# Score buffers by kind of work in an attention stage, and another chain of steps in expert routing

### Which function is being tuned?

```python
# attention: 16 heads of 8
h = rmsnorm(layernorm(x), norm_w); q, k, v = h @ Wq, h @ Wk, h @ Wv
q_phi, k_phi = taylor(q @ Wqf), taylor(k @ Wkf)       # [1, x, x_i*x_j]
lin = linear_attention_causal(q_phi, k_phi, v)        # y / (z + 1e-6)
win = softmax(q k^T / sqrt(8), 64 tokens back) @ v
x = x + layernorm(x) + concat([lin, win]) @ Wout
# experts (E = 8, hidden 512), before and after an RWKV layer
route = softmax(hn @ router_w + router_b); best = argmax(route)
y = silu(hn @ w1[best][:, :512]) * (hn @ w1[best][:, 512:]) @ w2[best]
x = x + y * max(route)
```

### Which lines change?

In attention, PSUM is now six one-bank slots. The two parts of a unit always take banks 0-1 and 2-3. Jobs of preparation and finishing take bank 4 or 5 in turn, the maxima both. Jobs that filled two banks (qk, norm, back) are split into one-bank jobs, and some stand elsewhere in the list. q, k and the second k have loading semaphores of their own; the first loads of batch 0 are in the order second k, q, then k, and batch 0's units wait for the first two. GpSimd's scales for the last two groups move behind units of batch 0. In routing, tile counts come from integer bit operations, several copies and products are gone, the product with the tile number goes to GpSimd, and the lane comparison is two instructions in place of 32.

```diff
-    jobs = [("feat", 0, 0, 0), ... ("qk", 0, 0, 0), ("turn", 1, 0, 0), ("k2", 0, 0, 0), ("qk", 1, 0, 0), ("k2", 1, 0, 0), ("v", 0, 0, 0)]
+    opening = [("feat", 0, 0, 0), ... ("proj", 0, 0, 0), ("proj", 0, 1, 0), ("turn", 1, 0, 0), ("proj", 0, 2, 0), ("proj", 1, 0, 0), ...]
+    jobs = [(*job, k % 6) for k, job in enumerate(opening)]
+    side = [4]
+    def extra(kind, b, n):
+        jobs.append((kind, b, n, 0, side[0]))
+        side[0] = 9 - side[0]
...
-            jobs += [("unit", b, n, 0), ("unit", b, n, 1)]
-            if b == 0 and n < 4:
-                jobs += [("max", 0, 2 * n, 0), ("max", 0, 2 * n + 1, 0)]
+            jobs += [("unit", b, n, 0, 0), ("unit", b, n, 1, 2)]
...
+            if n in (1, 3) and behind:
+                for half in range(2):
+                    extra("norm", b - 1, n - 1 + half)
+            if n == 2 + late and ahead:
+                extra("proj", b + 2, 0)
+                extra("proj", b + 2, 1)
...
+            if b == 0 and 2 <= n < 8:
+                jobs += [("max", 0, m, 0, 4) for m in ((n - 2,) if n < 6 else (2 * n - 8, 2 * n - 7))]
             if n >= 8 and after:
-                jobs.append(("max", b + 1, n - 8, 0))
+                jobs.append(("max", b + 1, n - 8, 0, 4))
-    return [(*job, k % SLOTSC) for k, job in enumerate(jobs)]
...
-        sc = ctx.enter_context(nc.psum_tensor("scores", [P, SLOTSC, 1024], F32))
+        sc = ctx.enter_context(nc.psum_tensor("scores", [P, 6, T], F32))
...
+            store_all(0)
+            sp.wait_ge(stored[0], SPLIT)
+            load_k2(0)
+            load_q(0)
+            sp.wait_ge(k2_loaded[0], LOADED)
+            sp.wait_ge(q_loaded[0], LOADED)
+            sp.wait_ge(pads_s, 1)
+            load_k(0)
+            sp.wait_ge(k_loaded[0], LOADED)
+            store_all(1)
...
-            for g in range(3, len(GROUPS)):
-                scales(g)
+                if (kind, b, a) == ("unit", 0, 1) and n in (4, 7):
+                    scales(3 if n == 4 else 4)
...
-                        pe.wait_ge(qk_loaded[u], LOADED * (b // 2 + 1))
+                        pe.wait_ge(q_loaded[u], LOADED * (b // 2 + 1))
                         pe.sem_inc(pe_go, 1)
-                        pe.wait_ge(k2_loaded[u], LOADED // 2 * (b // 2 + 1))
+                        pe.wait_ge(k2_loaded[u], LOADED * (b // 2 + 1))
...
-            ch.link(V.tensor_copy(tot[:].rearrange("p e t -> p (e t)"), cnt_ps[:, 1, 0:E * NT]))
-            ch.link(V.tensor_tensor(place[:], count[:].unsqueeze(2).broadcast_to([P, E, NT]),
-                                    steps[:].unsqueeze(1).broadcast_to([P, E, NT]), ALU.is_gt))
-            ch.link(V.tensor_reduce(tiles[:], place[:], AX.X, ALU.add))
+            ch.link(V.tensor_scalar(over[:], count[:], float(P - 1), None, ALU.add))
+            ch.link(V.tensor_scalar(over[:], over[:], -P, None, ALU.bitwise_and))
+            ch.link(V.tensor_copy(tiles[:], over[:]))
...
+            ch.link(V.tensor_copy(slot[:], slotf[:]))
+            ch.link(V.tensor_scalar(slot[:], slot[:], P - 1, None, ALU.bitwise_and))
+            V.tensor_copy(lane[:], slot[:])
...
-            V.tensor_tensor(intile[:, :, 0, :], intile[:, :, 2, :], tileno[:].unsqueeze(2).broadcast_to([P, NT, SLOTS]),
-                            ALU.mult).then_inc(tile_s, 1)
-            ch.link(V.tensor_reduce(lane[:], reached[:], AX.X, ALU.add))
-            ch.link(V.scalar_tensor_tensor(lane[:], lane[:], -float(P), slotf[:], ALU.mult, ALU.add))
-            for t in range(NT):
-                at = V.tensor_scalar(atlane[:, t, :], lanes[:], lane[:, t:t + 1], None, ALU.is_equal)
-                if t % TPB == TPB - 1:
-                    at.then_inc(tile_s, 1)
+            for lo in range(0, NT, HALVES):
+                V.tensor_tensor(atlane[:, lo:lo + HALVES, :], lanes[:].unsqueeze(1).broadcast_to([P, HALVES, P]),
+                                lane[:, lo:lo + HALVES].unsqueeze(2).broadcast_to([P, HALVES, P]), ALU.is_equal)\
+                    .then_inc(tile_s, 1)
...
+            nc.gpsimd.tensor_tensor(intile[:, :, 0, :], intile[:, :, 2, :], tileno[:].unsqueeze(2).broadcast_to([P, NT, SLOTS]),
+                                    ALU.mult).then_inc(lane_s, 1)
```

More of the change, by code:

```diff
@@ L27 @@
 NEG = -1.0e30
-SLOTSC = 3
 E = 8
@@ L123, in plan @@
+    jobs = [(*job, k % 6) for k, job in enumerate(opening)]
[3 more added lines that the diff above has]
+        side[0] = 9 - side[0]
     for b in range(B):
-        before, after, ahead = b > 0, b + 1 < B, b + 2 < B
+        behind, after, ahead = b > 0, b + 1 < B, b + 2 < B
         for n in range(UNITS):
-            jobs += [("unit", b, n, 0), ("unit", b, n, 1)]
-            if b == 0 and n < 4:
-                jobs += [("max", 0, 2 * n, 0), ("max", 0, 2 * n + 1, 0)]
[L129 to L144, removed]
-            if n >= 8 and after:
-                jobs.append(("max", b + 1, n - 8, 0))
@@ L147, in plan @@
-    jobs += [("norm", B - 1, 0, 0), ("norm", B - 1, 1, 0), ("back", B - 1, 0, 0), ("out", B - 1, 0, 0)]
-    return [(*job, k % SLOTSC) for k, job in enumerate(jobs)]
+            jobs += [("unit", b, n, 0, 0), ("unit", b, n, 1, 2)]
+            late = 0 if behind else 1
+            if n == 0 and behind:
+                extra("negmax", b, 0)
+            if n == late and ahead:
+                extra("turn", b + 2, 0)
+            if n in (1, 3) and behind:
+                for half in range(2):
+                    extra("norm", b - 1, n - 1 + half)
@@ new lines, in plan @@
+            if n == 2 + late and ahead:
+                extra("proj", b + 2, 0)
+                extra("proj", b + 2, 1)
+            if n == 4 + late:
+                if ahead:
+                    extra("proj", b + 2, 2)
+                if after:
+                    extra("v", b + 1, 0)
+            if n == 5 and behind:
+                extra("back", b - 1, 0)
+                extra("back", b - 1, 1)
+            if n == 7 and behind:
+                extra("out", b - 1, 0)
+            if b == 0 and 2 <= n < 8:
+                jobs += [("max", 0, m, 0, 4) for m in ((n - 2,) if n < 6 else (2 * n - 8, 2 * n - 7))]
@@ L151, in build_attention @@
+            if b == 0 and n == 8:
+                extra("negmax", 0, 0)
+            if n >= 8 and after:
+                jobs.append(("max", b + 1, n - 8, 0, 4))
+    for kind, count in (("norm", 4), ("back", 2), ("out", 1)):
+        for n in range(count):
+            extra(kind, B - 1, n)
+    return jobs
 def build_attention(nc, x_tiles, norm_w, Wq, Wk, Wv, Wqf, Wkf, Wout, X, ident, identb, mv, rstd, stats, half):
@@ L227, in build_attention, with wide @@
         block = ctx.enter_context(nc.Block())
+        def wide(bank):
+            return sc[:, bank:bank + 2, :].rearrange("p a t -> p (a t)")
         def unit_no(b, n):
@@ L254, in store, with store_all, load @@
                         sp.dma_start(parts_dram[n, b, m], parts[:, u, n, part]).then_inc(stored[u], 16)
-            def store_qk(b):
-                sp.wait_ge(qk1_s, b + 1)
+            def store_all(b):
                 for n in range(2):
+                    sp.wait_ge(part1_s, 3 * b + n + 1)
                     store(b, n, 0)
-                sp.wait_ge(qk_split, b + 1)
-                for n in range(2):
+                    sp.wait_ge(parts_s, 3 * b + n + 1)
                     for part in range(1, PARTS):
                         store(b, n, part)
-            def store_k2(b):
-                sp.wait_ge(k21_s, b + 1)
+                sp.wait_ge(part1_s, 3 * b + 3)
                 store(b, 2, 0)
-                sp.wait_ge(k2_split, b + 1)
+                sp.wait_ge(parts_s, 3 * b + 3)
                 for part in range(1, PARTS):
                     store(b, 2, part)
-            def load(b, n, dst, loaded, issued):
+            def load(b, n, dst, loaded):
                 src = parts_dram[n, b].rearrange("m (d x h) t -> x (m d) (h t)", x=2, h=NP)
@@ L315, in _ @@
                         .then_inc(wo_s, 16)
-            sp.wait_ge(pads_s, 1)
[L317 to L324, removed]
+            store_all(0)
[4 more added lines that the diff above has]
+            sp.wait_ge(q_loaded[0], LOADED)
+            sp.wait_ge(pads_s, 1)
+            load_k(0)
+            sp.wait_ge(k_loaded[0], LOADED)
+            store_all(1)
+            sp.wait_ge(stored[1], SPLIT)
+            load_k2(1)
+            load_q(1)
+            sp.wait_ge(pads_s, 2)
+            load_k(1)
             for b in range(B):
@@ L399, in _ @@
                     sel.then_inc(masked_s, 1)
+                if (kind, b, a) == ("unit", 0, 1) and n in (4, 7):
+                    scales(3 if n == 4 else 4)
+                if (kind, b, n, a) == ("unit", 0, 9, 1):
+                    ch.link(nc.gpsimd.tensor_scalar(shift[:], mv[:, :, 0], -1.0, None, ALU.mult))
+                    ch.link(nc.gpsimd.tensor_tensor(shift[:], shift[:], rstd[:], ALU.mult))
```

(110 more changed lines are left out.)

137 lines of the change are left out of this document (62 added, 75 removed).

### Where does the old version spend its time?

How to read it: one execution, slowest core, us unless ns; L and a number is a source line. 1 busy time by engine, 2 the same in 40 slices (tenths; PEclk the granted TensorE clock), 3 DMA queues, 4 the chain that set the end, 5 groups by cost and what they waited for, 6 DMA issues and landing times. The chain is left out here.

```text
span 929.2 us, 23354 instructions
## 1 busy us (share of the span) xinstructions
PE 707.4 (76%) x9043; PEld 495.6 (53%) x9043; DVE 497.9 (54%) x1108; ACT 408.0 (44%) x577; POOL 402.1 (43%) x654
## 2 busy tenths in 40 slices
PE   3179798988888889985729999913997626999970
PEld 2033545454544455554619999911444625999970
DVE  6964445544554443516575555513897765555532
ACT  1047576767675757780113333302573112333320
POOL 4664151514242425333015666524895403666630
PEclk9669999999999999996559999965998556999995
DMA  4885343444343432003551111121000051111216
GB/s 127 181 187 143 71 135 68 138 85 124 79 133 71 141 72 40 8 3 123 173 77 41 44 45 43 39 75 37 0 1 0 2 90 25 44 44 44 44 30 181
DMA packets 66251, 69.84 MB, mean 75 GB/s; under 512 B 11552, under 2 KB 60320, under 8 KB 63840
## 3 DMA queue, kind: packets, MB, share of 16 engines
q1 hardware_dynamic: 59856, 57.81, 25.4%
q0 software_dynamic: 4992, 10.27, 4.4%
q10 hardware_dynamic: 1296, 0.27, 0.2%
HBM read 37.61 MB, written 30.70 MB: 74 GB/s over the span
## 5 line engine op out<-in xcount | busy, mean ns | idle before, releaser
L397 POOL TENSOR_SCALAR_AFFINE_SELECT prob<-prob 128x256 f32<-128x256 f32 x256 | 103.7, 421 | 220.9 <-ACT prob L449 218.9
L449 ACT ACTIVATE prob<-scores 128x768 f32<-128x768 f32 (+1 forms) x192 | 164.7, 883 | 74.8 <-PE scores L590 73.9
L1120 PE MATMUL ffn_up<-ffn_xTs,ffn_w1c 128*128 128x128 f32 x1248 | 155.8, 279 | 1.0 <-DVE ffn_xTs L1091 1.0
L1120 PEld LDWEIGHTS ffn_up<-ffn_xTs,ffn_w1c 128*128 128x128 f32 x1248 | 149.0, 195 | 1.5 <-issue 1.5
L639 PE MATMUL acc<-prob,vpad 128*32 128x64 f32 (+4 forms) x3072 | 129.3, 298 | 13.1 <-issue 11.8
L1031 POOL DMA_INDIRECT ffn_xt<-ffn_xn_dram,tokens x78 | 75.9, 973 | 97.2 <-SPq L997 74.1
L1066 ACT ACTIVATE ffn_sa<-ffn_up 128x512 f32<-128x512 f32 x78 | 46.6, 597 | 156.1 <-PE ffn_up L1120 156.1
L560 DVE TENSOR_REDUCE mx<-scores 128x8 f32<-128x1024 f32 x64 | 78.0, 1223 | 68.5 <-PE scores L620 67.8
L1042 POOL DMA_INDIRECT y_dram<-ffn_yo,tokens x78 | 76.8, 985 | 81.6 <-DVE ffn_yo L1076 81.6
L1131 PE MATMUL ffn_y_ps<-w2s,ffn_hgT 128*128 x624 | 90.0, 287 | 4.3 <-DVE ffn_hgT L1102 2.0
L590 PE MATMUL scores<-qs,k2s 48*128 48x256 bf16 (+3 forms) x512 | 69.7, 312 | 29.8 <-DMA ks<-parts_dram 22.6
(11 more groups left out here) (222 smaller groups left out, 1095.8 us busy)
## 6 DMA issues: line engine op xcount, KB each, us to landing
parts_dram<-parts SPq DMA_DIRECT2D x144, 128.0 KB, 1.9
k2s<-parts_dram SPq DMA_DIRECT2D x16, 384.0 KB, 4.7
qs<-parts_dram SPq DMA_DIRECT2D x16, 384.0 KB, 4.8
ks<-parts_dram SPq DMA_DIRECT2D x16, 384.0 KB, 4.6
ffn_xn_dram<-xn SPq DMA_DIRECT2D x8, 516.0 KB, 9.7
w1s<-in_L_ffn_w_dram SPq DMA_DIRECT2D x8, 512.0 KB, 8.2
w2s<-in_L_ffn_w_dram SPq DMA_DIRECT2D x8, 256.0 KB, 8.3
yg<-y_dram SPq DMA_DIRECT2D x8, 256.0 KB, 6.1
```

Source lines behind the costliest of these rows:

```text
L397: sel = nc.gpsimd.affine_select(out=m, in_=m, compare_op=ALU.is_ge, fill=0.0, base=0, pattern=[[0, 2], [1, P]], channel_multiplier=-1)
L449: nc.scalar.activation(prob[:, n % RP, a, :].rearrange("p (h n) -> p h n", h=2)[:, :, 0:w], ps.rearrange("p (h n) -> p h n", h=2)[:, :, 0: ...
L1120: mm = nc.tensor.matmul(up[:, s % 2, a, P * k:P * k + P], w1c[:, s % 2, a, P * k:P * k + P], xT[:, s % R, :], start=True, stop=True)
```

### What were the times without the change?

| | before |
|---|---|
| median of 3 runs | 923.71 us (918.34 to 928.37) |
| profiled execution: time, span | 930.97 us, 929.2 us |
| PE busy | 707.4 us (76%) |
| DVE busy | 497.9 us (54%) |
| ACT busy | 408.0 us (44%) |
| POOL busy | 402.1 us (43%) |
| mean granted TensorE clock | 0.872 |

### What was expected?

TensorE was taken to set the pace in attention, and one VectorE chain in routing. Gains of 5 (opening) + 4 (first batch) + 7 (steady attention) + 10 (routing) = 26 us gave 898 us, range 880 to 914 us.

### What happened to the run time?

New time over old: 0.9847, so faster.

The changed kernel took 910.06 us (median of 4 runs, 905.37 to 913.56) against 924.4 us (918.34 to 928.37, 4 runs) for the kernel before: a ratio of 0.9847, 95% interval 0.9807 to 0.9887, or 14 us less. A gain of 1.5% is less than the 2% from which a kernel counts as faster here, so the two count as the same. The profiled execution took 910.95 us, with a span of 909.2 us.

A forecast was written before the change was run, and what follows sets the result against it.

The forecast's parts named there:

- Opening and first batch: Start of attention: waiting for two load pairs gives about 5 us, moving GpSimd's scale chain and spreading first maxima perhaps 4 us.
- about 5 us earlier: Opening: first scores wait for two of three load pairs, not the keys, saving a third of 16.8 us.
- should give perhaps 4 us more in the first batch: First batch: GpSimd's scale chain moved behind the first units and first maxima spread, perhaps 4 us gained.
- Steady batches: Steady attention: separate one-bank slots remove most preparation waits, some 12 us; lost third unit slot and ScalarE waits leave 7 us net.
- The waits named in the forecast: Steady attention: TensorE waits where preparation shares three score slots with units, as 5.7 us for normalisation; some 12 us in all.
- Routing: Both expert layers' VectorE chain: shorter steps and token product released in halves give net 5 us a layer, 10 us together.
- 1.46 + 1.48 + 1.3 = 4.24 us: Routing, per layer: tile-number product leaves VectorE (1.46 us), lane reduction disappears (1.48 us), copies go against small steps (1.3 us net).
- the later token product: Routing, per expert layer: the token product, released in halves, gives back about 0.8 us.
- the lane comparison, 32 instructions made into two: Routing, per layer: 32 lane comparisons (6.36 us) become two of 2,048 elements, 4.8 us together.
- the tile-number product (1.46 us) moves to GpSimd: Routing, per expert layer: this product leaves VectorE's chain for GpSimd, with its 1.46 us counted as gained.
- The way to a slower kernel: Attention: two unit slots leave no slack; 128 units each stall TensorE 0.3 us, 38 us against 19 gained, 943 us; slower 0.04.

### Why was the prediction right in sign and too high in size?

The forecast was 898 us in a range of 880 to 914 us; the measured time was 910.06 us, inside the range but near its slow end. Of the 26 us of gain forecast 14 us came, and with them the outcome "same", to which the forecast had given a chance of 0.10 against 0.86 for "faster".

The main cause of the gain is in two halves. The shorter routing chain, put alone into the kernel before, gave 6.7 us (ratio 0.9927). The rest, some 7 us, is attention's. By the traces it is gained behind batch 0, some 3.6 us of it in attention's last steps; batch 0 itself ends only 0.4 us earlier, because its new list of jobs makes it longer by about as much as its scores start earlier (10.9 us, 37.27 against 48.14 us). That early start has to be there all the same: with the first unit made to wait for the keys again, some 6 us of the gain were gone, and with GpSimd's scale chains put back in front of the units all of attention's gain was (0.9975 of the time before, with the new routing in, where the changed kernel has 0.9847).

Of the 12 us that are missing, the opening and the first batch account for 8.6 (9 forecast, 0.4 seen in the traces) and routing for 3.3 (10 forecast, 6.7 measured). The split is rough, since two traces of one and the same attention ended 8.8 us apart.

**Opening and first batch, forecast 9 us.** The forecast took a third of the 16.8 us from the first load to the first scores, "about 5 us earlier". That part came to 6.5 us; with loads that are issued 4.4 us earlier, which the forecast left out, the lead at the first scores is 10.9 us. The step that failed is the next one, that moving GpSimd's chain and spreading the first maxima "should give perhaps 4 us more in the first batch". The first half of it was right: with the move undone, TensorE waited 11.2 us for the first mask. The second half did not come, and the new list as a whole had the opposite sign: with the spread maxima among the projections of a later batch, batch 0 took 49.5 us from its first square to its first window unit where it had taken 39.0, so that the window units began at 87.45 against 87.82 us. It was just as long (50.4 us) when its scores started at 46.14 us, nearly as late as before, so the new list makes it so and not the early start. Nor does the clock: over batch 0 the mean granted clock was 0.77 before and 0.78 after, while TensorE's idle time grew from 5.1 to 14.4 us. When batch 0's maxima were done ahead of the projections, the kernel took 903.62 us (0.9777 against 0.9847, intervals that just overlap); put back to their old place, where they wait for keys that now come last, it took 918.94 us. Which waits make batch 0 long stays open: two other traces of the new list, with the maxima spread, took 46.5 us for it, and the one with the maxima first 45.8 us.

**Steady batches, forecast 7 us net.** About 7 us did come behind batch 0, but not in the way forecast; that the size is near is luck. The waits named in the forecast shrank (5.7 to 1.6 us for the normalisation), yet with all jobs again in three rotating slots of two banks these waits came back in part (2.3 us in place of 1.3 from 150 to 415 us) and the time stayed, 0.9855 against 0.9847 of the time before. The step that failed is the reading that a wait which disappears is time saved: from the first square of batch 2 to the last exponential TensorE stood idle for 22.4 us with rotating slots and for 22.6 us with separate ones. A gain in the later batches is there all the same. From the first square of batch 2 to the end of attention the two traces of the old attention (the kernel before, and that with the new routing alone) took 279.5 and 276.7 us, the seven of kernels with the new job list (the changed one and six variants) 266.3 to 272.4 us; up to the last exponential TensorE's idle time was 28.5 and 25.5 us in the two and 19.0 to 22.6 us in the seven. What part of the list brings it was not separated, but for one piece that the forecast didn't have: the end. From the last exponential to attention's last sum (which ends at 430.45 us in the trace before, not at about 420) the kernel before takes 15.3 us and the changed one 11.7 us, since the halved jobs for normalising and turning follow each other without long pauses. Both traces of the old attention have 15.3 us there, the seven others 11.7 to 12.8 us. In the kernel before, these are the last steps:

```profile
407.29 7.85 ACT L453 ACTIVATE prob<-scores 128x1024 f32<-128x1024 f32 x8
...
423.73 1.09 PE L745 MATMUL scores<-ident,ytok 128*128 128x128 f32 x8 [2.19 <-DVE ytok L551]
...
425.94 3.78 PE L755 MATMUL scores<-wo,yT 128*128 128x128 f32 x16 [1.11 <-ACT yT L442]
...
429.76 0.69 DVE L557 TENSOR_TENSOR X<-scores,X 128x512 f32<-128x512 f32 x1 [6.08 <-PE scores L755]
```

and in the changed kernel:

```profile
406.73 1.03 ACT L474 ACTIVATE prob<-scores 128x1024 f32<-128x1024 f32 x1 [2.21 <-PE scores L617]
...
415.41 0.63 PE L754 MATMUL scores<-ident,ytok 128*128 128x128 f32 x4 [0.32 <-DVE ytok L564]
...
416.72 2.05 PE L764 MATMUL scores<-wo,yT 128*128 128x128 f32 x16 [0.69 <-ACT yT L463]
...
418.81 0.69 DVE L571 TENSOR_TENSOR X<-scores,X 128x512 f32<-128x512 f32 x1 [3.55 <-PE scores L764]
```

The same 16 products of the output take 3.78 us before and 2.05 us after.

**Routing, forecast 10 us, measured 6.9 us by the traces** (24.67 to 21.23 us a layer). The steps ahead of the comparison lost 4.27 us, where 1.46 + 1.48 + 1.3 = 4.24 us were forecast, and the later token product gave back 0.63 us of the 0.8 forecast. The term that was wrong is the lane comparison, 32 instructions made into two: 6.36 us was to become 4.8 and became 6.56. The size of one was right (2.28 us, where 2.4 was taken); the second took 4.37 us because GpSimd's product ran beside it. The step that failed is "the tile-number product (1.46 us) moves to GpSimd", taken as free. With the product back on VectorE both comparisons took 2.28 us and the stage 20.66 us: the move to GpSimd saved VectorE 1.46 us and cost it 2.09.

The Trainium skill, "SBUF — State Buffer", section "Who interferes with whom", says that a VectorE instruction with two SBUF inputs contends with a GpSimd instruction that reads SBUF, and that the one that issues second waits for the other. The traces agree: 4.37 us beside the product, 2.28 us without it.

**The way to a slower kernel**, TensorE stalled by ScalarE at two unit slots, did not come: the score products of linear units waited 2.2 us in all for ScalarE from 85 to 405 us, against 2.7 us in the same part of attention before.

### What carries over to other kernels?

A wait in the trace does not say what its removal gives. On an engine that works through a list in order other waits can take it over, as the 3 us or so that came and went with the separate slots; and a pause can cost more than its length, as at the end of attention, where the products behind it ran at half the clock. Undo the removal on the chip before it is counted. An earlier start is kept only if everything that the first units need (masks, maxima, other loads) comes earlier too, in the order in which the in-order engines meet it. Work moved to another engine is free only if it does not hold up the engine it was moved from; look at the duration of the instruction that runs beside it.

### What did the runs show of the hardware that was not expected?

GpSimd's product of 1,248 bf16 elements, which VectorE does in 1.46 us, spans 4.25 us (458.19 to 462.44 us) and so most of the two comparisons. The first comparison, at 2.28 us, ends at about 460.30 us; the product ends 2.14 us later, and the second comparison 2.14 us after that, about the length of one comparison alone. The two engines seem to have taken turns: comparison, product, comparison. If they did, the product itself takes about 2.1 us, an estimate from these rows.

The granted TensorE clock at the end of attention differed between the two kernels (busy times of each engine, then clock, DMA share, GB/s; the kernel before first):

```profile
425.00:430.00 5.00, 3.78 (x16) 3.49 (x16) 0.24 (x1) 0.88 (x1) 0.00 (x0) 0.50 0.00 0
```

```profile
416.00:419.00 3.00, 2.09 (x17) 1.86 (x16) 0.19 (x1) 0.60 (x1) 0.00 (x0) 1.00 0.00 0
```

Before, TensorE had paused 2.19 and 1.11 us ahead of the output products, the granted clock fell to half as the second pause began (at about 424.8 us), and it ran them at 1.2 GHz; after, its pauses were 0.31 to 0.81 us and it ran them at 2.4 GHz. That gave 1.73 us in products that the change did not touch. It repeats: 3.78 us in the other trace of the old attention and 2.05 us in five more with separate banks. With the split jobs in rotating slots the pauses were 1.17 and 0.69 us, the clock fell in the middle (mean 0.62), and the products took 3.17 us.
